# A decoder kernel's leaf stage: leaf products filled with zeros to the whole array, and one more bf16 matmul in each block of two trees

## The chip, the cores and the metric

The kernel runs on one core of a Trainium2 chip, as one launch. A time is device microseconds of that core from the start to the end of one execution; several executions are given by their median. The profile is of one execution of its own; its span is what the instructions cover.

## The reference

The input x has 2 x 1024 rows of 256. Six sublayers follow, each on the layer-normed x and added to it: self attention with ternary weights, cross attention to 77 context rows, a mixture of 8 experts, self attention with rotary positions, a second cross attention, and last a "fast feedforward" attention. The change touches this last one alone:

```python
def _fff(x, node_w, node_b, w1, b1, w2, b2):
    cur = jnp.zeros((N,), jnp.int32)
    for _ in range(DEPTH):                     # 4 levels, 15 nodes, 16 leaves
        score = jnp.einsum('nd,nd->n', xf, node_w[cur]) + node_b[cur]
        cur = 2 * cur + 1 + (score >= 0).astype(jnp.int32)
    leaf = cur - N_NODES
    sel = jax.nn.one_hot(leaf, N_LEAVES, dtype=xf.dtype)
    hidden = jax.nn.relu(jnp.einsum('nd,ldh->lnh', xf, w1) + b1[:, None, :]) * sel.T[:, :, None]
    out = jnp.einsum('lnh,lho->no', hidden, w2) + sel @ b2
q, k, v = (_fff(x, ...) for each of three trees)   # leaf width h is 64, d and o are 256
attn = jax.nn.softmax(jnp.einsum('bqd,bkd->bqk', q, k) * scale, axis=-1)
return jnp.einsum('bqk,bkd->bqd', attn, v)
```

## The kernel before, in words

All engines run the sublayers in order, each engine with its own program of hand-placed semaphore waits; the order of the code is the order of the work on every engine. Activations stay in SBUF, tiled by 128 rows; partial results are in the eight banks of PSUM (`ps`), most other buffers are cut out of one large tile, `arena`, and are therefore called `arena` in the profile.

The last sublayer, `leaves()`, has one such function per engine. First PE scores all nodes (L521), DVE turns the scores into a one-hot leaf per row and tree, and PE counts rows before each row and leaf with bf16 matmuls of ones against the one-hot table (L773; `oh_pad`, `ones_b`). From the counts DVE works out where each row goes when rows are sorted by leaf (L1430 to L1446, once for each tree; the semaphore `cumrd` counts these). POOL scatters the normed rows to DRAM by indirect DMA (`leaf_in`, L1602), 16 for each of three trees.

A tree then has 31 blocks of 128 sorted rows (`NBLK`), and all rows of a block belong to one leaf. The trees run one after another, so b goes from 0 to 92. Per block:

- SP loads rows two blocks at a time into one of two buffers (`xb`, L1811), and stores results two blocks at a time (`leaf_out`, L1823). Its program alternates: the load two groups ahead, then the wait for a group's last copy (`oc`) and the store of it.
- PE turns the block, `turn` (two transposes, L785); DVE copies the turned rows to `xb_t` (L1452).
- ACT copies the leaf's weights out of the tree's table: `wb1` (L1015, 2 x 64 columns) and `wb2` (L1017, 65 partitions by 257; row 64 is the second bias, column 256 the first). Each has three buffers.
- PE multiplies, `hidden` (L795): two matmuls, stationary operand `wb1` of 128 rows by 64 columns, moving operand `xb_t` of 128 columns. A float32 matmul is two instructions in the profile, so four stand there per block.
- ACT applies bias and relu into rows 0 to 63 of `hb` (L1025). Row 64 of `hb` is one, set beforehand.
- PE multiplies again, `leaf_rows` (L803): one matmul over 65 rows, 256 columns moved (two instructions). DVE copies the result to `ob` (L1461).

PE's loop interleaves three blocks: at step b it does `turn(b + 1)`, `hidden(b)`, `leaf_rows(b - 1)`. From b = 66 on (tree 3), every second step also turns key rows of tree 1's result, four whole transposes (`keys_turn`, L814), which ACT copies out (L1037). When a tree has been stored, POOL gathers its rows back into their order (L1613, 16 indirect DMAs). SP loads the third tree's tables after the first tree's last group. After the last block follows the attention over q, k and v (L836, L844, L855, L865), with float32 matmuls of 128 by 128 weights.

Of the kernel before, what the change touches and what calls it, by code (L numbers as in the profile page):

```python
# [20 lines left out]
ACT = mybir.ActivationFunctionType  # L21
AX = mybir.AxisListType

P = 128
B, S, D = 2, 1024, 256
N = B * S
NT = N // P
KD = D // P
# [3 lines left out]
CH = 512  # L32
# [3 lines left out]
NLEAF, LEAFW, NNODE = 16, 64, 15  # L36
NBLK = N // P + NLEAF - 1
# [173 lines left out]
def decoder_kernel(nc, d, out):  # L211
    ctx = ExitStack()
    with ctx:
# [15 lines left out]
        ones_b = sb("ones_b", [P, P], BF16)  # L229
# [24 lines left out]
        def cut(words, dt=F32):  # L254
            a = arena[:, top[0]:top[0] + words]
            top[0] += words
            assert top[0] <= AW, top[0]
            return a if dt == F32 else a.bitcast(dt)
# [98 lines left out]
        leaf_w1 = [cut(KD * F_).rearrange("p (k e n) -> p k e n", k=KD, e=NLEAF)]  # L357
# [8 lines left out]
        oh_pad = [cut((front + front + NLEAF) // 2, BF16) for _ in range(3)]  # L366
# [9 lines left out]
        f_slots = [cut(NT, U32) for _ in range(3)]  # L376
        xb = [cut(2 * D).rearrange("p (s n) -> p s n", s=2) for _ in range(2)]
        xb_t = [cut(KD * P).rearrange("p (k n) -> p k n", k=KD) for _ in range(2)]
        wb1 = [cut(KD * LEAFW).rearrange("p (k n) -> p k n", k=KD) for _ in range(3)]
        wb2 = [cut(ROWW) for _ in range(3)]  # L380
        hb = [cut(P) for _ in range(2)]
        ob = [cut(2 * D).rearrange("p (s n) -> p s n", s=2) for _ in range(2)]
# [14 lines left out]
        ps = ctx.enter_context(nc.psum_tensor("ps", [P, 8, CH], F32))  # L397
# [28 lines left out]
        def vlink(v, ins):  # L426

            nv[0] += 1
            ins.then_inc(ev, 1)
            v.wait_ge(ev, nv[0])  # L430
# [9 lines left out]
        f = {n: sem("fff_" + n) for n in (  # L440
            "nodes", "nd", "oh", "cum", "cumrd", "xs", "xl", "tab0", "tab1", "in0", "in1", "turn", "xt", "bw", "hm", "hr",
            "om", "oc", "b1", "b1in", "st0", "st1", "one", "kturn", "kcopy", "qturn", "qcopy", "sc", "mx", "ex",
            "ptp", "ptev", "ptev_v", "o", "oev")}
# [41 lines left out]
        def _(pe):  # L485
# [278 lines left out]
            def leaves():  # L764
                n = 5
                pe.wait_ge(s_ln["ln_ev"], LN["ln_ev"] * n + NT // 2)
                node_scores(NT // 2 - 1)
                for i, tree in enumerate(TREES):
# [3 lines left out]
                    for k in range(NT + 1):  # L772
                        mm = pe.matmul(ps[:, 6 + i % 2, 0:front + NLEAF], (ones_b if k else tri_b)[:, :],  # L773
                                       oh_pad[tree][:, front - k * NLEAF:2 * front + NLEAF - k * NLEAF],
                                       start=(k == 0), stop=(k == NT))
                    mm.then_inc(f["cum"], 1)

                def turn(b):
                    i, r = divmod(b, NBLK)
                    g = i * 16 + r // 2  # L780
                    pe.wait_ge(f[f"in{g % 2}"], 16 * (g // 2 + 1))
                    if b >= 2:
                        pe.wait_ge(f["xt"], b - 1)
                    for k in range(KD):
                        mm = pe.transpose(ps[:, b % 2, k * P:(k + 1) * P], xb[g % 2][:, r % 2, k * P:(k + 1) * P],  # L785
                                          ident[:, :])
                    mm.then_inc(f["turn"], 1)

                def hidden(b):
                    pe.wait_ge(f["xt"], b + 1)  # L790
                    pe.wait_ge(f["bw"], 2 * b + 2)
                    if b >= 2:
                        pe.wait_ge(f["hr"], b - 1)
                    for k in range(KD):
                        mm = pe.matmul(ps[0:LEAFW, 2 + b % 2, 0:P], wb1[b % 3][:, k, :], xb_t[b % 2][:, k, :],  # L795
                                       start=(k == 0), stop=(k == KD - 1))
                    mm.then_inc(f["hm"], 1)

                def leaf_rows(b):
                    pe.wait_ge(f["hr"], b + 1)  # L800
                    if b >= 2:
                        pe.wait_ge(f["oc"], b - 1)
                    pe.matmul(ps[:, 4 + b % 2, 0:D], hb[b % 2][0:LEAFW + 1, :], wb2[b % 3][0:LEAFW + 1, 0:D],  # L803
                              start=True, stop=True).then_inc(f["om"], 1)

                def keys_turn(u):
# [9 lines left out]
                    mm.then_inc(f["kturn"], 1)  # L816

                pe.wait_ge(f["one"], 1)
                turn(0)
                for b in range(3 * NBLK):  # L820
                    if b + 1 < 3 * NBLK:
                        turn(b + 1)
                    hidden(b)
                    if b:
                        leaf_rows(b - 1)
                    if b >= 2 * NBLK + 4 and b % 2 == 0 and b // 2 - NBLK - 2 < NT // 2:
                        keys_turn(b // 2 - NBLK - 2)
# [57 lines left out]
            for n in range(SUBLAYERS):  # L885
# [3 lines left out]
                if n in AT:  # L889
                    a, s, o, _, _ = AT[n]  # L890
# [8 lines left out]
        def _(act):  # L899
# [101 lines left out]
            def leaves():  # L1001
                def take_leaf(b):
                    i, r = divmod(b, NBLK)
                    tab = i % 2
                    if r == 0:
                        act.wait_ge(f[f"tab{tab}"], TAB * (i // 2 + 1))
                        act.wait_ge(f["b1"], 16 * 6)
                        act.activation(leaf_w2[tab][0:LEAFW, :, D:D + 1].rearrange("p (c a) n -> p a c n", a=2),
                                       leaf_b1[0:LEAFW, TREES[i], :, :].unsqueeze(3), ACT.Copy).then_inc(f["b1in"], 1)
                        act.wait_ge(f["b1in"], i + 1)  # L1010
                        act.wait_ge(f[f"blocks{i}"], 1)
                    if b >= 3:
                        act.wait_ge(f["om"], b - 2)
                    leaf = act.value_load(blk_leaf[i][0:1, r:r + 1], min_val=0, max_val=NLEAF - 1)
                    act.activation(wb1[b % 3][:, :, :].unsqueeze(2), leaf_w1[tab][:, :, bass.ds(leaf, 1), :], ACT.Copy)\  # L1015
                       .then_inc(f["bw"], 1)
                    act.activation(wb2[b % 3][0:LEAFW + 1, :].unsqueeze(1),  # L1017
                                   leaf_w2[tab][0:LEAFW + 1, bass.ds(leaf, 1), :], ACT.Copy).then_inc(f["bw"], 1)

                def relu(b):  # L1020
                    act.wait_ge(f["hm"], b + 1)
                    if b >= 2:
                        act.wait_ge(f["om"], b - 1)
                    act.wait_ge(f["bw"], 2 * b + 2)
                    act.activation(hb[b % 2][0:LEAFW, :], ps[0:LEAFW, 2 + b % 2, 0:P], ACT.Relu,  # L1025
                                   bias=wb2[b % 3][0:LEAFW, D:D + 1]).then_inc(f["hr"], 1)

                act.wait_ge(f["one"], 1)
                take_leaf(0)
                for b in range(3 * NBLK):  # L1030
                    if b + 1 < 3 * NBLK:
                        take_leaf(b + 1)
                    relu(b)
                    if b >= 2 * NBLK + 4 and b % 2 == 0 and b // 2 - NBLK - 2 < NT // 2:
                        u = b // 2 - NBLK - 2
                        act.wait_ge(f["kturn"], u + 1)
                        act.activation(fk_t[:, :, 2 * u * P:(2 * u + 2) * P],  # L1037
                                       ps[:, 6 + u % 2, :].rearrange("p (k n) -> p k n", k=KD), ACT.Copy)\
                           .then_inc(f["kcopy"], 1)
                def take_queries(t):  # L1040
                    act.wait_ge(f["qturn"], t + 1)
                    act.activation(fq_t[:, :, t * P:(t + 1) * P],
                                   ps[:, 2 * (t % 2), 0:D].rearrange("p (k n) -> p k n", k=KD), ACT.Copy)\
                       .then_inc(f["qcopy"], 1)

                take_queries(0)
                take_queries(1)
                for t in range(NT):
                    act.wait_ge(f["mx"], t + 1)
                    if t >= 2:  # L1050
                        act.wait_ge(f["ptp"], t - 1)
                    act.activation(f_p[t % 2], ps[:, 2 * (t % 2):2 * (t % 2) + 2, :].rearrange("p a n -> p (a n)"),
                                   ACT.Exp, bias=f_nmx[:, t:t + 1], scale=D ** -0.5,
                                   accum_out=f_sum[:, t:t + 1]).then_inc(f["ex"], 1)
                    act.wait_ge(f["ptp"], t + 1)
                    if t >= 2:
                        act.wait_ge(f["o"], t - 1)
                    act.activation(f_pt[t % 2][:, 0:4, :], ps[:, 4, :].rearrange("p (k n) -> p k n", n=P), ACT.Copy)\
                       .then_inc(f["ptev"], 1)
                    if t + 2 < NT:  # L1060
                        take_queries(t + 2)

            for n in range(SUBLAYERS):
                layer_norm(n)
                if n in AT:
                    a, s, o, _, _ = AT[n]
# [8 lines left out]
        def _(dve):  # L1075
# [313 lines left out]
            def leaves():  # L1389
# [4 lines left out]
                dve.memset(n_zero, 0.0)  # L1394
                for i in range(2):
                    dve.memset(leaf_w2[i][LEAFW:LEAFW + 1, :, D:D + 1], 0.0)
                dve.memset(hb[0][LEAFW:LEAFW + 1, :], 1.0)
                dve.memset(hb[1][LEAFW:LEAFW + 1, :], 1.0).then_inc(f["one"], 1)
                vlink(dve, dve.memset(ones_row, 1.0))
                vlink(dve, dve.memset(blk_sum, 0.0))  # L1400
                vlink(dve, dve.tensor_tensor_scan(blk_at, ones_row, blk_sum, 0.0, ALU.add, ALU.add))
# [509 lines left out]
```

## Time and profile before

| what | value |
|---|---|
| median of 3 runs | 2080.42 us (2066.36 to 2086.21) |
| profiled execution | 2069.6 us |
| its span | 2067.8 us |
| mean granted clock of TensorE in it | 0.847 |
| PE busy | 1613.2 us (78%) |
| DVE busy | 1181.2 us (57%) |
| ACT busy | 884.7 us (43%) |

In the profile PE is TensorE's matmul and PEld its weight load, which can run beside a matmul. The granted clock is a share of 2.4 GHz: 0.50 is 1.2 GHz and 1.00 is 2.4 GHz; a value between is a stretch that has both. Ends of matmuls are modelled, so starts are the safer numbers. A releaser is what ended an idle time.

### The profile page before, as it was taken

The page shows a single profiled execution, that of the slowest core. Times are in us where ns is not written, and L with a number is a line of the kernel's source. Part 1 is how long each engine was busy: PE and PEld are TensorE (multiplying, and loading weights), DVE is VectorE, ACT ScalarE, POOL GpSimd, SP SyncE. Part 2 cuts the span into 40 slices and gives each one's busy share as a digit, 9 for nine tenths or more (in the row PEclk, how much of TensorE's full clock was granted, in tenths as well). Part 3 has the DMA queues.
Part 4 walks back from the last instruction along what each step waited for, and adds up shares of the span by engine and source line. Part 5 has one row for each costly group of instructions (what it writes and reads, how often), then busy time and mean ns, then how long its engine had stood idle before and what let it go on. Part 6 is the DMA issues. An engine that isn't in the chain of part 4 may idle for free.

```text
span 2067.8 us, 23513 instructions
## 1 busy us (share of the span) xinstructions
PE 1613.2 (78%) x8319; PEld 863.9 (42%) x8319; DVE 1181.2 (57%) x2194; ACT 884.7 (43%) x1309; POOL 278.8 (13%) x346
## 2 busy tenths in 40 slices
PE   2799999986488479567999999986882497986887
PEld 1243333334235468433433333252371264553555
DVE  6498989967666201267889998565463132222222
ACT  1327777773244122122377777732620132342221
POOL 2001111100010200341010010000105303023000
PEclk7899999998689589877999999996975555568999
DMA  4803447000360344128022430039236235343000
GB/s 143 228 27 73 114 115 137 6 2 1 95 125 2 123 149 159 51 77 202 1 32 32 53 42 2 2 94 197 34 91 195 97 100 161 97 132 93 11 10 21
DMA packets 126979, 171.89 MB, mean 83 GB/s; under 512 B 22903, under 2 KB 92523, under 8 KB 126736
## 3 DMA queue, kind: packets, MB, share of 16 engines
q1 hardware_dynamic: 111440, 138.60, 28.2%
q0 software_dynamic: 15424, 31.80, 4.8%
q8 instruction: 67, 1.10, 0.2%
q14 instruction: 48, 0.39, 0.1%
HBM read 100.73 MB, written 69.29 MB: 82 GB/s over the span
## 4 chain that ended last, share of the span: by engine, by line
PE 53%; DVE 24%; issue 9%; DMA 5%; ACT 4%; another core or an unknown queue 3%; POOL 1%; SPq 1%; ACTq 0%; POOLq 0%; DVEq 0%
PE ps L627 12%; DVE arena L1153 12%; PE ps L574 9%; PE ps L803 4%; PE ps L649 4%; PE ps L795 3%; PE ps L865 3%; PE ps L844 3%; PE ps L749 3%; PE ps L760 3%; PE ps L586 2%; ACT arena L974 2%; PE ps L494 2%; DMA arena<-leaf_in 2%
## 5 line engine op out<-in xcount | busy, mean ns | idle before, releaser
L1153 DVE TENSOR_REDUCE arena<-ps 128x2 f32<-128x1024 f32 (+2 forms) x800 | 675.5, 887 | 118.0 <-PE ps L574 63.6
L974 ACT ACTIVATE arena<-ps 128x1024 f32<-128x1024 f32 (+1 forms) x576 | 558.9, 1023 | 279.1 <-PE ps L649 277.0
L574 PE MATMUL ps<-k_stack,q_stack 48*128 48x512 f32 x1024 | 312.1, 484 | 69.4 <-DVE arena L1153 42.4
L627 PE MATMUL ps<-arena 128*32 128x512 f32 x2304 | 313.3, 616 | 4.0 <-ACT norm L966 2.5
L574 PEld LDWEIGHTS ps<-k_stack,q_stack 48*128 48x128 f32 x1024 | 126.7, 187 | 366.7 <-DVE arena L1153 313.9
L649 PE MATMUL ps<-q_stack,k_stack 50*128 50x512 f32 x1024 | 251.7, 431 | 5.6 <-ACT arena L974 2.3
L1575 POOL DMA_DIRECT2D q_stack<-arena x128 | 66.0, 522 | 725.8 <-DVEq L1182 702.5
L649 PEld LDWEIGHTS ps<-q_stack,k_stack 50*128 50x128 f32 x1024 | 126.6, 187 | 49.5 <-ACT arena L974 31.5
L1461 DVE COPY arena<-ps 128x256 f32<-128x256 f32 x93 | 39.6, 426 | 171.4 <-PE ps L803 134.2
L494 PE MATMUL ps<-ident,norm 128*128 128x128 f32 x192 | 44.1, 397 | 108.9 <-DVE norm L1093 108.5
L803 PE MATMUL ps<-arena 65*128 65x256 f32 x186 | 102.2, 649 | 19.0 <-issue 16.0
L795 PE MATMUL ps<-arena 128*64 128x128 f32 x372 | 94.4, 402 | 23.4 <-DVE arena L1452 20.1
L1473 DVE TENSOR_REDUCE arena<-ps 128x1 f32<-128x1024 f32 x16 | 19.6, 1225 | 134.7 <-PE ps L844 117.5
L785 PE MATMUL ps<-ident,arena 128*128 128x128 f32 x186 | 54.7, 394 | 44.1 <-DMA arena<-leaf_in 44.1
L1015 ACT ACTIVATE arena<-arena 128x128 f32 x93 | 28.9, 311 | 135.5 <-PE ps L803 96.6
L627 PEld LDWEIGHTS ps<-arena 128*32 128x32 f32 x2304 | 46.1, 109 | 92.2 <-issue 67.9
L865 PE MATMUL ps<-arena 128*128 128x256 f32 x256 | 60.9, 391 | 30.3 <-issue 25.6
L494 PEld LDWEIGHTS ps<-ident,norm 128*128 128x128 f32 x192 | 34.8, 216 | 116.2 <-issue 108.4
L795 PEld LDWEIGHTS ps<-arena 128*64 128x64 f32 x372 | 60.4, 201 | 51.4 <-issue 29.7
L998 ACT ACTIVATE arena<-ps,arena 128x256 f32<-128x256 f32 x64 | 30.3, 473 | 116.5 <-PE ps L749 116.5
L586 PE MATMUL ps<-norm,arena 128*128 128x512 f32 x128 | 65.5, 649 | 14.3 <-DVE arena L1123 13.5
L1025 ACT ACTIVATE arena<-ps,arena 64x128 f32<-64x128 f32 x93 | 33.6, 361 | 92.5 <-issue 37.2
(223 smaller groups left out, 2056.2 us busy)
## 6 DMA issues: line engine op xcount, KB each, us to landing
arena<-in_moe_w SPq DMA_DIRECT2D x16, 1024.0 KB, 7.8
q_stack<-q_parts SPq DMA_DIRECT2D x192, 64.0 KB, 5.4
k_stack<-k_parts SPq DMA_DIRECT2D x96, 128.0 KB, 6.1
leaf_in<-arena POOLq DMA_DIRECT2D x3, 4096.0 KB, 17.2
arena<-q_parts SPq DMA_DIRECT2D x96, 128.0 KB, 4.6
arena<-leaf_in SPq DMA_DIRECT2D x45, 256.0 KB
leaf_out<-arena SPq DMA_DIRECT2D x45, 256.0 KB
q_parts<-arena SPq DMA_DIRECT2D x16, 512.0 KB, 7.5
```

What stands on the lines that cost most here:

```text
L494: mm = pe.transpose(ps[:, u % 2, (k * 2 + t) * P:(k * 2 + t + 1) * P], xn[:, 2 * u + t, k * P:(k + 1) * P], ident[:, :])
L574: mm = pe.matmul(ps[:, bank + c - first, :], queries(a, gi, j, False, qc * CH + qt * P, P), keys(a, gi, j, False, kc * CH, CH), start=True ...
L586: mm = pe.matmul(ps[:, u % 2, 0:w], wts[which][:, k, hh * P:(hh + 1) * P], src[:, k, c:c + w], start=(k == 0), stop=(k == KD - 1))
L627: mm = pe.matmul(ps[32 * j:32 * j + 32, 4, :], va[:, t, h * VW:h * VW + 32], probs[n % 2][:, j, :], start=(kt == 0), stop=(kt == a.ktiles ...
L649: mm = pe.matmul(ps[0:a.krows, 2 * pr + j % 2, :], keys(a, gi, j, True, kt * P, a.krows), queries(a, gi, j, True, qc * CH, CH), start=True ...
L749: mm = pe.matmul(ps[:, 1 + u % 3, 0:C_], w1e[e % 3][:, k, ht * P:(ht + 1) * P], disp_t[e % 2][:, k, :], start=(k == 0), stop=(k == KD - 1))
L795: mm = pe.matmul(ps[0:LEAFW, 2 + b % 2, 0:P], wb1[b % 3][:, k, :], xb_t[b % 2][:, k, :], start=(k == 0), stop=(k == KD - 1))
L803: pe.matmul(ps[:, 4 + b % 2, 0:D], hb[b % 2][0:LEAFW + 1, :], wb2[b % 3][0:LEAFW + 1, 0:D], start=True, stop=True).then_inc(f["om"], 1)
L865: mm = pe.matmul(ps[:, 6 + t % 2, 0:D], f_pt[t % 2][:, kt, :], fv[:, (t // 8) * 8 + kt, :], start=(kt == 0), stop=(kt == S // P - 1))
L974: act.activation(probs[n % 2][0:a.krows, 2 * pr:2 * pr + 2, :], ps[0:a.krows, 2 * pr:2 * pr + 2, :], ACT.Exp, scale=scale)\
L1153: dve.tensor_reduce(dst, src, AX.X, ALU.max).then_inc(s["mfree"], 1)
L1575: pool.dma_start(q_stack[slot][p:p + 1, qc, :, :].bitcast(F32) .rearrange("p j (q n) -> p (j q) n", n=P), row_parts[8 * par:8 * par + 8, h ...
```

## The change

Four edits. `wb1` gets 128 columns for each half instead of 64, the other 64 zero, so that `hidden` has a 128 by 128 stationary operand and writes all 128 partitions of its bank. `leaf_rows` takes all 128 rows of `hb` and `wb2`, where rows 65 to 127 are zero. DVE sets these zeros once, ahead of the planning. PE issues, in each block of the first two trees, one more matmul of 512 bf16 columns (L826 in the changed kernel) between `hidden` and `leaf_rows`; it multiplies `ones_b` and part of the one-hot table into PSUM bank 7, and nothing reads it. Since bank 7 also held counts, PE waits for all three `cumrd` before the first turn.

```diff
-        wb1 = [cut(KD * LEAFW).rearrange("p (k n) -> p k n", k=KD) for _ in range(3)]
+        wb1 = [cut(KD * P).rearrange("p (k n) -> p k n", k=KD) for _ in range(3)]
...
-                        mm = pe.matmul(ps[0:LEAFW, 2 + b % 2, 0:P], wb1[b % 3][:, k, :], xb_t[b % 2][:, k, :],
+                        mm = pe.matmul(ps[:, 2 + b % 2, 0:P], wb1[b % 3][:, k, :], xb_t[b % 2][:, k, :],
                                        start=(k == 0), stop=(k == KD - 1))
...
-                    pe.matmul(ps[:, 4 + b % 2, 0:D], hb[b % 2][0:LEAFW + 1, :], wb2[b % 3][0:LEAFW + 1, 0:D],
+                    pe.matmul(ps[:, 4 + b % 2, 0:D], hb[b % 2][:, :], wb2[b % 3][:, 0:D],
                               start=True, stop=True).then_inc(f["om"], 1)
...
                 pe.wait_ge(f["one"], 1)
+                pe.wait_ge(f["cumrd"], 3)
                 turn(0)
                 for b in range(3 * NBLK):
                     if b + 1 < 3 * NBLK:
                         turn(b + 1)
                     hidden(b)
+                    if b < 2 * NBLK:
+                        pe.matmul(ps[:, 7, :], ones_b[:, :], oh_pad[0][:, 0:CH], start=True, stop=True)
                     if b:
                         leaf_rows(b - 1)
...
-                    act.activation(wb1[b % 3][:, :, :].unsqueeze(2), leaf_w1[tab][:, :, bass.ds(leaf, 1), :], ACT.Copy)\
+                    act.activation(wb1[b % 3][:, :, 0:LEAFW].unsqueeze(2), leaf_w1[tab][:, :, bass.ds(leaf, 1), :], ACT.Copy)\
...
-                dve.memset(hb[0][LEAFW:LEAFW + 1, :], 1.0)
-                dve.memset(hb[1][LEAFW:LEAFW + 1, :], 1.0).then_inc(f["one"], 1)
+                for i in range(2):
+                    vlink(dve, dve.memset(hb[i][LEAFW:P, :], 0.0))
+                    dve.memset(hb[i][LEAFW:LEAFW + 1, :], 1.0)
+                for i in range(3):
+                    dve.memset(wb1[i][:, :, LEAFW:P], 0.0)
+                    ins = dve.memset(wb2[i][LEAFW:P, :], 0.0)
+                ins.then_inc(f["one"], 1)
```

On PE, in the loop over blocks, a step of the first tree stands like this before (`fff_in` is a landed load, `fff_xt` the turned rows, `fff_bw` the copied weights, `fff_hr` the relu, `fff_oc` the copied result):

```order
L785 MATMUL ps<-ident,arena 128x128 [waits fff_xt,fff_in0]
L785 MATMUL ps<-ident,arena 128x128
L795 MATMUL ps<-arena 64x128 [waits fff_hr,fff_bw,fff_xt]
L795 MATMUL ps<-arena 64x128
L803 MATMUL ps<-arena 128x256 [waits fff_oc,fff_hr]
```

and in the changed kernel:

```order
L785 MATMUL ps<-ident,arena 128x128 [waits fff_xt,fff_in0]
L785 MATMUL ps<-ident,arena 128x128
L795 MATMUL ps<-arena 128x128 [waits fff_hr,fff_bw,fff_xt]
L795 MATMUL ps<-arena 128x128
L826 MATMUL ps<-arena,ones_b 128x512
L803 MATMUL ps<-arena 128x256 [waits fff_oc,fff_hr]
```

Every step has one row more, without a wait, and L795 writes 128 by 128 in place of 64 by 128. The turns and their waits stand where they stood.

At the start of the loop PE has this before:

```order
L773 MATMUL ps<-arena,ones_b 128x272 x16
L785 MATMUL ps<-ident,arena 128x128 [waits fff_in0,fff_one]
L785 MATMUL ps<-ident,arena 128x128
L785 MATMUL ps<-ident,arena 128x128 [waits fff_in0]
L785 MATMUL ps<-ident,arena 128x128
L795 MATMUL ps<-arena 64x128 [waits fff_bw,fff_xt]
L795 MATMUL ps<-arena 64x128
```

and in the changed kernel:

```order
L773 MATMUL ps<-arena,ones_b 128x272 x16
L785 MATMUL ps<-ident,arena 128x128 [waits fff_in0,fff_cumrd,fff_one]
L785 MATMUL ps<-ident,arena 128x128
L785 MATMUL ps<-ident,arena 128x128 [waits fff_in0]
L785 MATMUL ps<-ident,arena 128x128
L795 MATMUL ps<-arena 128x128 [waits fff_bw,fff_xt]
L795 MATMUL ps<-arena 128x128
L826 MATMUL ps<-arena,ones_b 128x512
```

The first turn waits for `fff_cumrd` as well, and the two matmuls of the first block are followed by the additional one.

On DVE, at the start of the stage, ahead of the row that waits for the node scores (`fff_nd`), stands before:

```order
L1396 MEMSET arena 1x16 x2
L1397 MEMSET arena 1x128
L1398 MEMSET arena 1x128
L1399 MEMSET arena 128x31
L1400 MEMSET arena 128x31 [waits dve_order]
L1401 SCALAR_TENSOR_TENSOR arena<-arena 128x31 [waits dve_order]
```

and in the changed kernel, where L1413 is what L1405 was:

```order
L1399 MEMSET arena 1x16 x2
L1401 MEMSET arena 64x128
L1402 MEMSET arena 1x128 [waits dve_order]
L1401 MEMSET arena 64x128
L1402 MEMSET arena 1x128 [waits dve_order]
L1404 MEMSET arena 128x2x64
L1405 MEMSET arena 64x257
L1404 MEMSET arena 128x2x64
L1405 MEMSET arena 64x257
L1404 MEMSET arena 128x2x64
L1405 MEMSET arena 64x257
L1407 MEMSET arena 128x31
```

Eight fills have been added, all ahead of the wait for the scores; the wider ones fill 128 by 2 x 64 and 64 by 257.

## Rows read from the trace of the kernel before

**Rows 1.** The page's slices of the span: granted clock of TensorE, in tenths.
```profile
PEclk7899999998689589877999999996975555568999
```

**Rows 2.** Engine times by stretch, leaf stage; the first line names the columns.
```profile
core 0: us, PE busy (x) PEld busy (x) DVE busy (x) ACT busy (x) POOL busy (x), PEclk, DMA share, GB/s
1636.00:1702.00 66.00, 66.00 (x203) 42.09 (x201) 21.27 (x50) 24.68 (x77) 0.00 (x0) 0.50 0.31 95
1702.00:1737.00 35.00, 21.66 (x64) 12.82 (x64) 6.62 (x16) 7.96 (x25) 16.05 (x16) 0.50 0.71 191
1737.00:1797.50 60.50, 60.50 (x186) 38.66 (x185) 19.57 (x46) 22.60 (x69) 0.00 (x0) 0.50 0.31 94
1797.50:1832.00 34.50, 25.15 (x78) 15.92 (x78) 7.16 (x18) 8.83 (x28) 15.95 (x16) 0.50 0.44 133
1832.00:1845.00 13.00, 13.00 (x44) 8.94 (x43) 3.71 (x9) 6.08 (x17) 0.00 (x0) 0.50 0.31 101
1845.00:1880.00 35.00, 31.48 (x171) 20.68 (x170) 15.36 (x39) 19.36 (x60) 0.00 (x0) 1.00 0.43 133
```

**Rows 3.** Chain that ended last, tree 2: start us, us, engine and line.
```profile
1742.41 1.15 PE ps L803 x2
1743.57 0.43 PE ps L785 x2
1743.99 1.04 PE ps L795 x4
```

**Rows 4.** The same chain at the end of tree 3, two loads.
```profile
1858.21 0.44 PE ps L785 x2
...
1859.86 0.22 PE ps L785 x2
1860.08 0.58 PE ps L795 x4
1860.67 0.64 PE ps L803 x2
1861.34 0.44 DVE arena L1461
...
1862.19 3.00 DMA arena<-leaf_in
...
1865.66 4.19 DMA arena<-leaf_in
```

**Rows 5.** Timeline of PE in the last attention: start us, us, what.
```profile
1930.75 3.70 PE L865 MATMUL ps<-arena 128*128 128x256 f32 x16 [1.95 <-issue]
1934.29 1.03 PE L855 MATMUL ps<-ident,arena 128*128 128x128 f32 x8
1935.17 3.60 PE L844 MATMUL ps<-arena 128*128 128x512 f32 x8
```

**Rows 6.** Timeline of PE at the counting matmuls L773.
```profile
1556.34 3.83 PE L773 MATMUL ps<-arena,ones_b 128*128 128x272 bf16 x16
1559.97 0.43 PE L773 MATMUL ps<-arena,tri_b 128*128 128x272 bf16 x1
```

**Rows 7.** Engine times by stretch around L773 and the first blocks.
```profile
1555.50:1562.00 6.50, 5.86 (x27) 3.92 (x28) 2.50 (x12) 0.00 (x0) 0.00 (x0) 0.50 0.95 267
1562.00:1569.00 7.00, 3.05 (x26) 2.34 (x24) 6.45 (x20) 1.23 (x4) 1.38 (x2) 0.98 1.09 354
1592.00:1596.00 4.00, 3.56 (x14) 2.43 (x14) 1.27 (x3) 0.68 (x3) 3.06 (x4) 0.50 0.70 230
1596.00:1599.00 3.00, 1.70 (x10) 1.00 (x8) 0.00 (x0) 0.30 (x1) 2.39 (x3) 0.98 0.37 140
```

**Rows 8.** Timeline: DVE before and after its planning, PE at the first turn.
```profile
1550.97 1.15 DVE L1405 TENSOR_TENSOR arena<-ps,node_b 128x384 f32<-128x384 f32 x2 [14.45 <-PE ps L521]
...
1573.71 0.18 DVE L1446 CAST arena<-arena 128x31 uint32<-128x31 f32 x1
...
1592.35 1.09 PE L785 MATMUL ps<-ident,arena 128*128 128x128 f32 x4 [27.30 <-DMA arena<-leaf_in]
```

## The prediction

> **What bounds the kernel now.** I read the 40 slices of the page first, then a table of engine times by stage, then the chain of waits inside the stages that the diff touches, then single stretches for the clock. The slices show one long low place of TensorE's clock outside short dips: slices 31 to 36 stand at 5 and 7, while PE is busy [rows 1]. That is the leaf stage, in which three trees of 31 blocks each run one after the other. Its table shows what ends last there [rows 2]: in tree 1 from 1636 to 1702 PE is busy 66.00 of 66.00 us, in tree 2 from 1737 to 1797.5 it is busy 60.50 of 60.50, both at a granted clock of 0.50, the lower of the two levels (1.2 GHz). DVE and ACT have about a third of that time. So PE at half clock is the bound, and every other engine waits for it. Between the trees, from 1702 to 1737 and from 1797.5 to 1832, PE is idle for a third of the time, while POOL gathers the rows of the finished tree and leaf loads land late. At the end of tree 3, from 1845 to 1880, the clock is 1.00 (2.4 GHz) and PE is no longer full.
>
> At the low clock the chain is PE alone, and repeats every 2.62 us, one block [rows 3]: two turns L785 0.43, four instructions of L795 1.04, two of L803 1.15. 
> At the high clock another chain ends last [rows 4]. A load of two blocks lands 3.00 us after its issue (1862.19), but it was issued only when the group two before had been turned, multiplied, copied out by DVE (0.44) and stored. From the turn at 1858.21 to the landing at 1865.19 are 6.98 us, for two groups of two blocks, since two buffers go round: 1.75 us a block. PE's own work there is 0.22 + 0.58 + 0.64 = 1.44 us, so the buffers, not PE, set the pace.
>
> **The change part by part.**
>
> The padding of L795 and L803 to 128 by 128. Streaming does not grow, because time goes by columns moved and these stay 128 and 256. What goes is the 0.49 us a block: whole-array matmuls with new weights each follow one another with nothing between, also from one line to the next. At the high clock sixteen of L865 (256 columns) take 3.54 us from start to next line's start, 0.221 each; eight of L855 (128 columns) take 0.88, 0.110 each; then L844 begins at once [rows 5]. So a padded block is 6 x 0.213 + 2 x 0.427 = 2.13 us at the low clock and 6 x 0.110 + 2 x 0.221 = 1.10 at the high one.
>
> The added matmul, 62 times (trees 1 and 2), has 512 bf16 columns. Sixteen matmuls of L773, bf16 with 272 columns and the same ones as weights, take 1559.97 - 1556.34 = 3.63 us at 0.50, 0.227 each [rows 6, 7]. By columns that is 0.427 us for 512, and half of it, 0.21, at the high clock. It waits for nothing and nobody waits for it: a block is 2.13 + 0.43 = 2.56 us at the low clock (now 2.62) and 1.31 at the high one.
>
> The clock. This is the term that decides. In this trace the clock rose where PE moved whole-array matmuls without gaps: L773 ran from 1556.34 on, the stretch to 1562 has 0.50 and the next 0.98 [rows 6, 7]. The leaf blocks themselves lifted it once, at their start: 1592 to 1596 is granted 0.50, and 1596 to 1599 is at 0.98 [rows 7]; by the program's order the first two blocks are turns and L795 alone, before the first L803. Then PE stood idle and it fell. With L803 in every block it did not rise in 66 us of unbroken work, and it rose in tree 3 after whole-array turns L814 had been mixed in. Padding makes every matmul 128 rows high, and closes the gaps; the extra matmul fills what is left. That the padding is zeros I do not expect to matter: L773's moving operand is a one-hot table with a zero front, and the clock rose on it. I take it that the clock rises in each tree some 4 to 6 us after steady work begins. It should stay: in tree 3 it stays 1.00 from 1845 to 1880 with PE waiting for loads [rows 2], and the changed blocks do more work in the same pace.
>
> What is late next, once PE runs at 1.31: the load loop of 1.75 us. Its PE part would shrink a little (closed gaps against two added matmuls, about 0.3 of 6.98 us, so 1.67 a block), and its transfer part can grow: one load took 4.19 us [rows 4], by which the loop is 8.17 us, 2.04 a block. I take 1.75, the pace which the trace itself shows.
>
> The other edits cost nothing that lies on the path. DVE's eight additional fills (at about 0.2 us, as L1446 has for a small tile, 1.6 us; at twice that for the wide ones, 2.4) stand before L1405, where DVE waits 14.45 us for PE [rows 8]; without that cover they would cost just that. PE's new wait for the third count stands before the first turn, which waits 27.30 us for a DMA until 1592.35; DVE has finished the whole planning by 1573.89 (L1446), and queued behind the waiting turn are only leaf matmuls [rows 8]. ACT writes the same 128 elements a partition at another stride: nothing. POOL's and SP's instructions are not moved.
>
> The sum. Tree 1: 66.0 / 2.62 = 25.2 blocks by 0.87 us less = 21.9. Tree 2: 60.5 / 2.62 = 23.1 blocks, 20.1. Tree 3 from 1832 to 1845: two key turns (eight turns of 0.213, 1.7 us) and 4.3 blocks, 13.0 us in all, become 0.9 + 4.3 x 1.75 = 8.4, 4.6 less [rows 2]. Against that, in each of these three stretches some 4 to 6 us pass at the low clock, two blocks of 2.56 instead of 1.75: 5 us lost in all. The two stretches between trees: PE is busy 21.66 and 25.15 us there, so between nothing and half of it, 23 us, can go; transfers end last in them, so I take 4. Tree 3 after 1845: 0 to 2 us, taken as 1. Together 46.6 us less. The profiled execution took 2069.6 us (span 2067.8), so it becomes 2023. That execution is 10.8 us below the median of the runs shown; from that median it is 2034. I predict between the two: 2028.
>
> The forecast's own ends: with 1.67 us a block, 23 us between trees and short rises, 24 + 22 + 5 + 23 + 2 - 4 = 72 less, 1998; with 2.04 us, nothing between trees, 14.6 + 13.4 + 3 - 5 = 26 less, 2044 from the profiled execution and 2054 from the median.
>
> **The rivals.**
>
> First, the clock rises, but transfers at the quicker pace slow one another down, or the clock falls back in the waits for loads. For it: the 4.19 us load, and 133 GB/s in the quick stretch where the slow ones have 95 [rows 2]. Against it: the load before that one landed in 3.00 us [rows 4], and the clock held. Price as at the forecast's poor end: 2.04 us a block, 26 us less, 2044 to 2054.
>
> Second, the clock does not rise, because zeros do not count as work or because the whole stage is judged otherwise than I think. Then only the closed gaps stand against the added matmul: 2.56 for 2.62, 0.06 x 48 = 3 us less: about 2067 to 2077, no change. For it: 66 us at 0.50 with PE busy throughout. Against it: L773 and the start of tree 1.
>
> Third, slower: the weight loads stay open although all matmuls have one shape, because the waits between lines (the counts from ACT and DVE) hold them back, not the shape. Then the clock stays low, each block is 2.62 + 0.43 = 3.05 us, for 48 blocks in the stretches where PE ends last and up to ten between them: 58 x 0.43 = 25 us more, 2095. It decides from the point where more than 0.43 of the 0.49 us stays. For it: the open loads stand just at the instructions with waits. Against it: the turn L785 has waits as well and follows L803 without a gap (1.15 + 0.43 + 1.04 is the whole 2.62, with L785 at its bare 0.43) [rows 3].
>
> The Trainium skill (TensorE: Matmul & The Clock Gate, Part 3, The mechanism) speaks for this rival: it says a weight load overlaps matmuls in flight only where their row groups differ, which matmuls over the whole array never do. By that rule all loads of a block would lie open and the time would be that of the third rival or more. The trace disagrees: L855's 128 by 128 weights change with each matmul, at 0.110 us a piece [rows 5].
>
> **How the numbers follow.** Forecast 0.70, first rival 0.16, second 0.09, third 0.05. About 1% (21 us) is what a measurement of this kernel can tell from no change. The forecast and nearly all of the first rival are faster by more than that: 0.85. Within 1% are the second and the poorest end of the first: 0.10. Slower: 0.05. The range from 2004 to 2060 leaves out the second and third rival and the forecast's best corner, under 2 in 10.
>
> **What would show it right or wrong.** Right: the table by stage has a clock near 1.00 in most of trees 1 and 2, blocks at 1.7 to 1.8 us, PE with idle time ended by leaf loads, L803's two instructions 0.43 to 0.45 us apart from start to end of stream, and no idle "issue" before L795 and L803. The trees end some 46 us sooner and the last attention is unchanged. Wrong: a clock of 0.50 in trees 1 and 2 (second rival); blocks of over 2.62 us (third); loads landing after 4 us (first); or time coming back between the trees, where the gathers would then start earlier but end no sooner.

## The result, and the profile after

The changed kernel takes 2021.68 us (median of 10 runs, 2013.21 to 2034.43); the kernel before took 2083.32 us beside it (median of 10 runs, 2064.68 to 2103.44). The ratio is 0.9731, with a 95% interval from 0.969 to 0.9772; it leaves out two executions of the kernel before, of 2100.15 and 2103.44 us, that were in a slower state. The forecast was 2028 us, in a range from 2004 to 2060. The profiled execution of the changed kernel took 2020.36 us (span 2018.6); that of before took 49.2 us more. By the ratio, of some 2077 us, the gain is 56 us; the stages before the leaves, which differ by up to 27.7 us between profiles, can make up the difference.

The page's slices answer to [rows 1]. Of the low place at slices 31 to 36, in which the clock stood at 5, and at 6 in the last of them (the 7 that the prediction read there is slice 30), a mixture of 6 to 9 is left:

```profile
PEclk7899999999669669959889999998696668978999
```

The engine times by stretch answer to [rows 2]. In the program's order the rows are most of tree 1, the stretch to tree 2, most of tree 2, the stretch to tree 3, and tree 3:

```profile
core 0: us, PE busy (x) PEld busy (x) DVE busy (x) ACT busy (x) POOL busy (x), PEclk, DMA share, GB/s
...
1642.00:1690.00 48.00, 39.09 (x239) 31.29 (x239) 20.80 (x52) 24.23 (x81) 0.00 (x0) 0.96 0.47 147
1690.00:1722.00 32.00, 16.50 (x74) 12.47 (x74) 6.43 (x16) 7.65 (x25) 16.05 (x16) 0.71 0.73 204
1722.00:1766.00 44.00, 34.47 (x216) 28.12 (x215) 18.90 (x48) 21.34 (x72) 0.00 (x0) 0.98 0.44 134
1766.00:1792.00 26.00, 12.84 (x58) 10.56 (x58) 4.56 (x11) 6.06 (x18) 15.96 (x16) 0.74 0.53 156
1792.00:1802.00 10.00, 8.90 (x45) 7.49 (x44) 4.00 (x11) 6.11 (x18) 0.00 (x0) 0.64 0.35 109
1802.00:1832.00 30.00, 25.72 (x174) 20.70 (x173) 15.57 (x39) 20.22 (x63) 0.00 (x0) 1.00 0.53 164
```

The reader is to see that the granted clock in the two full stretches is 0.96 and 0.98, where it was 0.50, and that PE is no longer full (39.09 of 48.00 us). DVE makes two copies a block, so the first stretch holds 26 blocks. At the old 2.62 us they would have taken 68.1, so 20.1 us are gone; the 24 blocks of 1722 to 1766 give 62.9 - 44.0 = 18.9.

The chain at the low clock answers to [rows 3]. This is the start of tree 2, before the clock rises there:

```profile
1721.14 0.43 PE ps L826
1721.56 0.85 PE ps L803 x2
1722.42 0.43 PE ps L785 x2
1722.85 0.85 PE ps L795 x4
1723.70 0.43 PE ps L826
```

L795 takes 0.85 where it took 1.04, and L803 0.85 where it took 1.15: the gaps of 0.19 and 0.30 are closed, and a block with the added matmul (L826) takes 1723.70 - 1721.14 = 2.56 us. The chain at the high clock answers to [rows 4]:

```profile
1666.93 0.22 PE ps L785 x2
1667.15 0.45 PE ps L795 x4
1667.59 0.22 PE ps L826
1667.81 0.45 PE ps L803 x2
...
1668.28 0.44 DVE arena L1469
...
1668.73 0.36 SPq L1831
...
1669.14 2.88 DMA arena<-leaf_in
...
1675.80 2.92 DMA arena<-leaf_in
```

A block on PE is 0.22 + 0.45 + 0.22 + 0.45 = 1.34 us by these rows. From one load's issue to that of the load two groups on, 1669.14 to 1675.80, are 6.66 us: the load loop now ends last, at 1.67 us a block. The waits of the first stretch say the same (us in all, times, longest): where PE and its weight loads wait, they wait for rows, but for one wait of 1.3 us for ACT, and of the waits listed none is at L795 or L803.

```profile
PEld ps L785 <- DMA arena<-leaf_in: 14.1, 13, 2.9
...
PE ps L785 <- DMA arena<-leaf_in: 7.5, 9, 2.5
```

By the timelines of PE, from the first L773 to the start of the last leaf product, the leaf stage takes 270.8 us where it took 323.0 (-52.2); what follows takes 186.7 where it took 188.7; and what stands before it, to which the change adds only fills that are covered by a wait, took 1561.0 where it took 1556.1 (+4.9). That is the whole of the 49.2 us. By tree, from its first to its last L803:

| | tree 1 | tree 2 | tree 3 |
|---|---|---|---|
| before | 112.5 us | 91.5 us | 70.7 us |
| after | 90.7 (-21.8) | 69.9 (-21.6) | 61.3 (-9.4) |

### The profile page after: what moved, and what is told of

It is laid out like the page before. It is cut to its first block, busy times and chain, and to the rows that moved or that the text cites. A ratio compares the mean times of both kernels' runs of the same rounds, so it can differ in the third digit from the quotient of the medians.

```text
span 2018.6 us, 23645 instructions
## 1 busy us (share of the span) xinstructions
PE 1538.3 (76%) x8381; PEld 841.1 (42%) x8381; DVE 1179.9 (58%) x2202; ACT 880.2 (44%) x1309; POOL 278.8 (14%) x346
## 4 chain that ended last, share of the span: by engine, by line
PE 48%; DVE 23%; issue 11%; DMA 9%; ACT 4%; SPq 2%; POOL 2%; another core or an unknown queue 1%; ACTq 0%; POOLq 0%; DVEq 0%
PE ps L627 12%; DVE arena L1156 12%; PE ps L574 9%; DMA arena<-leaf_in 4%; PE ps L649 4%; PE ps L868 3%; PE ps L749 3%; PE ps L760 3%; PE ps L847 3%; PE ps L586 2%; ACT arena L977 2%; PE ps L494 1%; PE ps L795 1%; PE ps L803 1%
## 5 line engine op out<-in xcount | busy, mean ns | idle before, releaser
L649 PEld LDWEIGHTS ps<-q_stack,k_stack 50*128 50x128 f32 x1024 | 127.8, 188 | 49.2 <-ACT arena L977 31.6
L1469 DVE COPY arena<-ps 128x256 f32<-128x256 f32 x93 | 39.6, 426 | 106.5 <-PE ps L803 68.3
L785 PE MATMUL ps<-ident,arena 128*128 128x128 f32 x186 | 41.4, 309 | 68.1 <-DMA arena<-leaf_in 64.7
L868 PE MATMUL ps<-arena 128*128 128x256 f32 x256 | 62.6, 399 | 30.9 <-issue 25.6
L795 PE MATMUL ps<-arena 128*128 128x128 f32 x372 | 64.8, 302 | 23.9 <-issue 19.9
L1460 DVE COPY arena<-ps 128x256 f32<-128x256 f32 x93 | 39.0, 420 | 74.1 <-PE ps L785 35.4
L803 PE MATMUL ps<-arena 128*128 128x256 f32 x186 | 62.6, 421 | 22.9 <-issue 22.9
```

What stands on the lines that cost most here:

```text
L649: mm = pe.matmul(ps[0:a.krows, 2 * pr + j % 2, :], keys(a, gi, j, True, kt * P, a.krows), queries(a, gi, j, True, qc * CH, CH), start=True ...
L795: mm = pe.matmul(ps[:, 2 + b % 2, 0:P], wb1[b % 3][:, k, :], xb_t[b % 2][:, k, :], start=(k == 0), stop=(k == KD - 1))
L803: pe.matmul(ps[:, 4 + b % 2, 0:D], hb[b % 2][:, :], wb2[b % 3][:, 0:D], start=True, stop=True).then_inc(f["om"], 1)
L868: mm = pe.matmul(ps[:, 6 + t % 2, 0:D], f_pt[t % 2][:, kt, :], fv[:, (t // 8) * 8 + kt, :], start=(kt == 0), stop=(kt == S // P - 1))
```

## The experiments

The theory was that the clock carries nearly all of the gain. The open question was which part of the change lifts it: the padding or the added matmul, and within the padding the rows or the columns. Ratios are against the kernel before, run beside each on the same chip; in the tables the leaf stage is counted as above.

**The padding without the added matmul.** Out of the changed kernel go its two parts that are not padding:

```diff
-                pe.wait_ge(f["cumrd"], 3)
                 turn(0)
...
-                    if b < 2 * NBLK:
-                        pe.matmul(ps[:, 7, :], ones_b[:, :], oh_pad[0][:, 0:CH], start=True, stop=True)
```

> The padding stays, the added bf16 matmul and its wait go. Theory (the clock is the term, and whole-array leaf products are enough to lift it): trees 1 and 2 run at a clock near 1.00 after a few us, blocks again at about 1.75 us behind the load loop, 40 to 60 us less than before, ratio 0.970 to 0.980, as with the full change. Rival A (the added matmul is what lifts the clock): clock 0.50 in trees 1 and 2, blocks of 2.13 us from closed gaps alone, 0.49 x 50 = 24 us less, ratio about 0.988.

Measured: 2013.46 us, ratio 0.9658 (0.9589 to 0.9727), lower than the 0.970 to 0.980 that were expected. The table by stretch has the clock up without the added matmul:

```profile
1640.00:1685.00 45.00, 34.17 (x216) 27.39 (x215) 21.76 (x54) 24.44 (x81) 0.00 (x0) 0.96 0.48 150
...
1715.00:1755.00 40.00, 30.09 (x192) 23.58 (x190) 19.33 (x48) 22.45 (x73) 0.00 (x0) 0.96 0.50 153
```

So the added matmul is not needed where the products are padded.

**The added matmul without the padding.**

```diff
+                pe.wait_ge(f["cumrd"], 3)
                 turn(0)
...
                     hidden(b)
+                    if b < 2 * NBLK:
+                        pe.matmul(ps[:, 7, :], ones_b[:, :], oh_pad[0][:, 0:CH], start=True, stop=True)
```

> The added bf16 matmul and its wait alone, no padding. Theory: L795 and L803 keep their shapes and open weight loads, the clock stays at 0.50 in trees 1 and 2, blocks of about 3.05 us, 20 to 27 us more than before, ratio 1.010 to 1.013. Rival A (the added matmul lifts the clock): clock near 1.00, blocks at the load loop's 1.75 us, 40 to 50 us less, ratio about 0.975. Rival B (both parts are needed together) gives the same as the theory here, and no gain in the run with the padding alone.

Measured: 2068.26 us, ratio 0.9899 (0.9816 to 0.9982). The expectation of a clock at 0.50 and a longer time fell. The table by stretch has trees 1 and 2 in its first two rows, and in the third tree 3, whose blocks don't have the matmul:

```profile
1680.00:1700.00 20.00, 17.95 (x101) 11.62 (x99) 8.51 (x23) 9.91 (x33) 0.00 (x0) 1.00 0.50 153
...
1745.00:1795.00 50.00, 42.62 (x209) 27.45 (x209) 19.41 (x49) 22.45 (x74) 0.00 (x0) 0.90 0.41 128
1803.00:1850.00 47.00, 40.84 (x133) 27.81 (x132) 11.30 (x27) 15.91 (x45) 15.85 (x16) 0.50 0.38 113
```

The clock rises where the matmul is added and stays at 0.50 in the tree without it, in one and the same execution. The gaps are still there in part: at the high clock the chain has this block (1.55 us, where the padded one has 1.31).

```profile
1757.40 0.22 PE ps L785 x2
1757.62 0.58 PE ps L795 x4
1758.21 0.32 PE ps L826
1758.53 0.43 PE ps L803 x2
```

At the low clock the most frequent period of the blocks with the matmul is 2.87 us, not 2.62 + 0.43 = 3.05: the added matmul takes up 0.18 us of the gaps. The leaf stage is 296.1 us, 26.9 less than before; of the whole runs that leaves 1%, under the 2% that would be called faster.

**Rows alone:** `leaf_rows` over all 128 rows, `hidden` with its 64 columns as before.

```diff
-                    pe.matmul(ps[:, 4 + b % 2, 0:D], hb[b % 2][0:LEAFW + 1, :], wb2[b % 3][0:LEAFW + 1, 0:D],
+                    pe.matmul(ps[:, 4 + b % 2, 0:D], hb[b % 2][:, :], wb2[b % 3][:, 0:D],
...
+                    vlink(dve, dve.memset(hb[i][LEAFW:P, :], 0.0))
...
+                    ins = dve.memset(wb2[i][LEAFW:P, :], 0.0)
```

> Only leaf_rows is padded, from 65 rows to 128; hidden keeps 64 columns, and there is no added matmul. Theory: the step to and from L795's 64 columns stays, so the open weight loads stay nearly whole (block 2.5 to 2.62 us at the low clock), but the clock rises, and the time is 30 to 50 us less, ratio 0.976 to 0.986. If the closed gaps are what matters and not the height of L803: no change, ratio 0.995 to 1.000.

Measured: 2031.78 us, ratio 0.9758 (0.9681 to 0.9835). The timeline of PE at the low clock, at the start of tree 2 (starts count; the durations overlap):

```profile
1718.76 1.22 PE L803 MATMUL ps<-arena 128*128 128x256 f32 x2
1719.78 0.64 PE L785 MATMUL ps<-ident,arena 128*128 128x128 f32 x2
1720.34 1.12 PE L795 MATMUL ps<-arena 128*64 128x128 f32 x4
1721.39 1.22 PE L803 MATMUL ps<-arena 128*128 128x256 f32 x2
```

From L803 to L803 are 2.63 us: nothing of the gaps is closed, although L803 now fills all rows. At the high clock the chain has the old 0.22 + 0.58 + 0.64 of [rows 4] as well:

```profile
1665.35 0.22 PE ps L785 x2
1665.56 0.58 PE ps L795 x4
1666.15 0.64 PE ps L803 x2
```

Yet the clock rose; this is most of tree 1:

```profile
1645.00:1690.00 45.00, 36.87 (x188) 23.20 (x187) 18.75 (x48) 21.14 (x71) 0.00 (x0) 0.96 0.44 137
```

The leaf stage takes 280.1 us, 42.9 less than before, and all of that is clock, since no gap has gone.

**Columns alone:** `hidden` fills 128 columns, `leaf_rows` keeps its 65 rows.

```diff
-                        mm = pe.matmul(ps[0:LEAFW, 2 + b % 2, 0:P], wb1[b % 3][:, k, :], xb_t[b % 2][:, k, :],
+                        mm = pe.matmul(ps[:, 2 + b % 2, 0:P], wb1[b % 3][:, k, :], xb_t[b % 2][:, k, :],
...
+                    ins = dve.memset(wb1[i][:, :, LEAFW:P], 0.0)
```

> Only hidden is padded, from 64 columns to 128; leaf_rows keeps 65 rows, and there is no added matmul. Theory: L803's 65 rows already count as the whole array for the weight load, so both open loads close and a block takes 2.13 us at the low clock, 24 us less; whether the clock rises with L803 at 65 rows is open: if not, ratio about 0.988; if it does, ratio 0.970 to 0.980. If the open loads come from the 65 rows instead, the block keeps 0.3 of its 0.49 us and the ratio is 0.993 to 0.997.

Measured: 2030.41 us, ratio 0.9742 (0.9668 to 0.9817). The same timeline:

```profile
1718.77 1.06 PE L795 MATMUL ps<-arena 128*128 128x128 f32 x4
1719.62 1.06 PE L803 MATMUL ps<-arena 65*128 65x256 f32 x2
1720.47 0.63 PE L785 MATMUL ps<-ident,arena 128*128 128x128 f32 x2
1720.90 1.02 PE L795 MATMUL ps<-arena 128*128 128x128 f32 x4
```

From L795 to L795 are 2.13 us: both gaps are closed, also the one that stood at L803, though L803 still has 65 rows. The weight loads (PEld) show where the gap lay. Before, the loads of L803 started late, after 0.33 us in which they waited for nothing that the profile shows; with the columns alone they start at once. The first line is from the kernel before, the second from this run:

```profile
1744.96 0.50 PEld L803 LDWEIGHTS ps<-arena 65*128 65x128 f32 x2 [0.33 <-issue]
...
1719.41 0.55 PEld L803 LDWEIGHTS ps<-arena 65*128 65x128 f32 x2
```

Its table by stretch has the clock up:

```profile
1645.00:1685.00 40.00, 30.34 (x193) 23.71 (x191) 19.62 (x49) 22.49 (x75) 0.00 (x0) 0.98 0.54 162
```

The leaf stage takes 264.8 us, about that of the padding alone (262.7). But the executions of the two on one chip lie from 2015.18 to 2036.59 us and from 2008.67 to 2017.73, so whether the rows add anything beside the columns stays open.

**Four row buffers in place of two**, to take the load loop off the end: with the whole change, with the kernel before, and with the padding alone.

```diff
-        xb = [cut(2 * D).rearrange("p (s n) -> p s n", s=2) for _ in range(2)]
+        xb = [cut(2 * D).rearrange("p (s n) -> p s n", s=2) for _ in range(4)]
...
-                        if g >= 2:
-                            sp.wait_ge(f["turn"], (g - 2) // 16 * NBLK + min(2 * ((g - 2) % 16) + 2, NBLK))
+                        if g >= 4:
+                            sp.wait_ge(f["turn"], (g - 4) // 16 * NBLK + min(2 * ((g - 4) % 16) + 2, NBLK))
```

> The full change with four row buffers in place of two, so that a load is issued four groups ahead. Theory (after the change the load loop of 3.3 us a group ends last in the quick stretches): no waits for leaf loads there, blocks at PE's 1.31 us or at ACT's pace of about 1.4, 48 blocks by 0.25 to 0.35 us and part of the stalls between trees: 12 to 30 us less than the full change, ratio to before 0.956 to 0.968. Rival (the transfers themselves are the limit at this pace, not when they are issued): same as the full change, 0.970 to 0.976.

Measured: 1998.1 us, ratio 0.9604 (0.9508 to 0.9699); leaf stage 244.5 us. The chain from 1665 to 1700 has no load in it any more:

```profile
by line: PE ps L795 42.2%; PE ps L803 31.5%; PE ps L785 15.0%; PE ps L826 12.3%; issue 2.9%
```

> The kernel before with four row buffers, no padding, no added matmul. Theory: PE at the low clock ends last in trees 1 and 2 and the loads are hidden anyway; the clock stays at 0.50 there; only waits at the ends of trees go, 0 to 15 us less, ratio 0.993 to 1.000. Rival (the waits for loads, not PE, hold the trees): ratio under 0.985.

Measured: 2073.31 us, ratio 0.9939 (0.9896 to 0.9983). PE stays the bound, at the low clock:

```profile
1652.00:1720.00 68.00, 67.57 (x206) 43.42 (x207) 22.31 (x53) 26.03 (x80) 0.00 (x0) 0.50 0.32 97
```

So the buffers alone are worth little, and the loads are not what held the clock down.

> Padding alone, without the added matmul, and four row buffers. Theory: blocks at ACT's pace of about 1.4 us or PE's 1.10, no waits for loads in the quick stretches, the same or up to 10 us less than the full change with four buffers: ratio 0.950 to 0.966, the best of all.

Measured: 1995.53 us, ratio 0.9588 (0.9475 to 0.9701), the lowest median of all; leaf stage 238.8 us. Its interval overlaps that of the whole change with four buffers, so the two are not told apart.

**Again, to tell the padding alone from the whole change.** Three further runs of kernels already shown: the change beside the four-buffer kernels, then the padding alone and the change on one chip with more executions.

> The full change once more, on the same chip as the other three, to compare with them: ratio 0.969 to 0.978. Against the padding alone, whose loop has no added matmuls, it should be some 5 to 10 us slower.

Measured: 2025.78 us, ratio 0.975 (0.963 to 0.9869).

> The padding alone once more, beside the full change on one chip. Theory (the added matmul is not needed for the clock and lies in the load loop, two of it per group's turn): about 0.16 us a block less than the full change at the high clock, the leaf stage from the counting matmuls to the last leaf product 6 to 12 us shorter, the whole 0.3 to 0.6% shorter: ratio to before 0.964 to 0.971. Rival (the added matmul keeps the clock up where the padding alone would let it fall): at least the full change's time.

Measured: 2011.63 us, ratio 0.963 (0.9593 to 0.9666).

> The full change, beside the padding alone on one chip: ratio 0.969 to 0.976, leaf stage some 271 us, 6 to 12 us longer than with the padding alone.

Measured: 2022.47 us, ratio 0.9676 (0.964 to 0.9711). On that chip the padding alone is 10.8 us lower in the median, but the ends of the two intervals, 0.9666 and 0.964, still overlap. The traces say a little more than the whole runs: the leaf stage takes 262.7 and 267.5 us with the padding alone, and 270.8, 272.8 and 271.6 us with the whole change. On the one chip that is 4.1 us, less than the 6 to 12 that were expected. By tree, from the first to the last L803 of each profile:

| | tree 1 | tree 2 | tree 3 |
|---|---|---|---|
| padding alone | 86.0, 86.2 us | 65.1, 69.3 | 62.2, 64.4 |
| whole change | 90.7, 91.2, 90.9 | 69.9, 69.5, 70.9 | 61.3, 62.6, 61.5 |

So the added matmul costs 4.5 to 5.2 us in tree 1. In tree 2 the difference is between 0.2 and 5.8 us, as the two profiles of the padding alone lie 4.2 us apart there. Tree 3 has the matmul in neither. No profile shows that the matmul gives anything beside the padding.

| parts | ratio | leaf stage | block at low / high clock |
|---|---|---|---|
| before | 1 | 323.0 us | 2.62 / 1.44 us |
| matmul | 0.9899 | 296.1 | 2.87 / 1.56 |
| rows | 0.9758 | 280.1 | 2.62 / 1.43 |
| columns | 0.9742 | 264.8 | 2.13 / 1.10 |
| rows, columns | 0.9658, 0.963 | 262.7, 267.5 | 2.13 / 1.10 |
| rows, columns, matmul | 0.9731, 0.975, 0.9676 | 270.8, 272.8, 271.6 | 2.56 / 1.31 |

The block times are the most frequent ones in the profile; for the kernels with the added matmul, those of the blocks that have it.

## Why the prediction came out, and where it did not

**The bound and the clock term: right.** PE at half clock was the bound of trees 1 and 2, and the clock rose in each of the three trees. The step that put the gain on the clock and not on the gaps holds up best: with the rows alone no gap closes, and 42.9 of the 52.2 us go all the same.

**What lifts the clock: too narrow.** The prediction gave three reasons together: matmuls 128 rows high, closed gaps, and the rest filled by the added matmul. Each part alone lifts it. With the rows alone the gaps stay open; with the columns alone L803 keeps 65 rows; with the matmul alone neither is padded. The expectation written for that last run, a clock of 0.50, was a clear miss of the same step. What the runs show is only this: unchanged blocks stayed at 0.50 for some 66 us in two kernels (before, and before with four buffers) and for 47 us in tree 3 of the kernel with the matmul alone, and blocks with any one of the three parts came to 0.90 to 1.00. It does not hang on single profiles: the mean granted clock of a whole execution was 0.853 to 0.862 with the matmul alone, 0.873 to 0.883 with the rows and 0.864 to 0.875 with the columns, in four executions each, and 0.826 to 0.845 in six of the kernel before beside them.

The blocks alone do not settle it either. In tree 3 of the kernel before the clock came up while key turns stood between unchanged blocks. The last of them is

```profile
1857.60 0.60 PE L814 MATMUL ps<-ident,norm 128*128 128x128 f32 x4
```

and from there to 1880 unchanged blocks by themselves, with waits for loads between them, went on at 1.00 [rows 2]. So a block that did not raise the clock in 66 us did not let it fall in 22 us. Which property of the work decides was not isolated, so it stays open.

**The gaps: the amount right, one cause wrong.** The block times of 2.56 and 1.31 us came as worked out. But the 0.30 us were put down to the step to L803's 65 rows. With the columns alone that step is still there, and its gap has gone; with the rows alone the step is gone, and the gap remains. Both gaps belong to L795's 64 columns: one on entering them, one on leaving.

**The load loop, the next bound: right in kind, a little short in its working.** The loop where loads end last takes 6.66 us, against the 6.98 that were taken; the prediction's other value, 0.3 less, was 6.68 (1.67 a block). Over whole stretches this is made up again, by the blocks at the low clock, by turns in which ACT ends last, and by two longer loads: 48.00 us for 26 blocks is 1.85, 44.00 for 24 is 1.83, where the forecast for tree 1, with a third of its 5 us for slow starts, comes to (25.2 x 1.75 + 1.7) / 25.2 = 1.82. The four buffers show that the loop was the bound: with them the whole change loses a further 26.3 us of its leaf stage (270.8 to 244.5).

**The term that was mis-sized: tree 3 at the high clock.** The two full stretches gave 20.1 + 18.9 = 39.0 us of the 52.2; the forecast had, slow starts taken off, 21.9 + 20.1 - 2 x 1.7 = 38.6. Tree 3 gave 9.4 us by the table by tree, where the forecast had 4.6 - 1.7 + 1 = 3.9. That leaves 3.8 for all else, mainly the stretches between the trees, where 4 was taken. So the leaf stage gave 5.6 us more than the sum of 46.6 because of tree 3, and there chiefly by the step that took 1 us, and 2 at most, for the part after the clock is up. At 1.00 in both kernels, the last 39 copies of DVE took 35.00 us before [rows 2] and take 30.00 after. PE's block there went from 1.44 to 1.10 us with no added matmul, and the load loop around it may have shortened with it; no run isolates this. The start of the sum, 2028 + 46.6 = 2074.6 us, was the middle between two executions' times, taken without a reason in the rows; that it lies within 3 us of the 2077 that were measured is luck.

**The other edits: at nothing, as costed.** In the timeline of DVE after, the added fills are done by 1543.67 and DVE then waits 12.14 us for PE, where it waited 14.45 (2.31 less, against an estimate of 1.6 to 2.4 for the fills); the first turn still waits for the rows' DMA. Both answer to [rows 8]:

```profile
1543.45 0.22 DVE L1409 TENSOR_TENSOR_SCAN arena<-arena 128x31 f32<-128x31 f32 x1
1555.81 1.15 DVE L1413 TENSOR_TENSOR arena<-ps,node_b 128x384 f32<-128x384 f32 x2 [12.14 <-PE ps L521]
```

```profile
1597.49 1.09 PE L785 MATMUL ps<-ident,arena 128*128 128x128 f32 x4 [29.09 <-DMA arena<-leaf_in]
```

**The rivals.** The first, slower transfers, did not come: at 147 and 134 GB/s, where it was 95, the loads that ended last within the trees took 2.82 to 3.24 us, but for two of 3.81 and 4.78 in tree 2 and a last one of 2.29; one of 11.26 stands between trees 1 and 2, where the kernel before has one of 12.37. The second, a clock that doesn't rise, fell in every run that had a part of the change. The third, weight loads held open by the waits between lines, fell as well: the waits are the same with the columns alone, and the gaps are closed. By the rule that stood behind it, from the Trainium skill (TensorE: Matmul & The Clock Gate, Part 3, The mechanism), a weight load overlaps matmuls in flight only where the row groups differ; the same section also lets a load into the background weight buffer go ahead. The first rule by itself, as the prediction took it, would keep every load of the padded block open; the trace after disagrees, with 0.85 us for L803's two whole-array matmuls at the low clock, bare streaming and no more. And its price was too high: the third rival's block of 3.05 us, which has the gaps and the matmul, measured 2.87.

## What to carry to other kernels

A stage in which one engine is 100% busy can still run at half its clock: read the granted clock of the stretch beside the busy time, and price a change that may lift it at both levels, with the next bound at the higher one. Zero padding of a float32 product to the whole array streams the same columns, so it cost nothing here, and once the clock is up the pace is that of the next loop, here two load buffers. When a change has several parts, try each alone: here any one of them lifts the clock, and by the traces one of the three, the added matmul, costs 3 to 10 us of the leaf stage beside the other two.

## What the hardware showed that was not expected

- In these runs the open weight load goes with the step in columns and not in rows: at the low clock 0.19 us at four matmuls of 64 columns and 0.30 us at the next line, whether that has 65 rows or 128, and nothing from 128 rows to 65 and back.
- One matmul of 0.43 us in a block of 2.6 us, by itself, took the granted clock from 0.50 to 0.90 and 1.00, and paid for itself: in its profile the leaf stage is 26.9 us shorter.
- The stages before the leaves, the same in all twelve profiles but for the fills, took from 1555.5 to 1583.2 us. The shortest had a mean granted clock of 0.89, the longest of 0.87. The 27.7 us between the two are over half of what the change gives, so single profiles were compared by stage and not by span.
